# Sandwich block on one core: mixing moved into the pair loop, clearing of the pair rows moved into the attention

## Chip, cores and metric

The kernel runs on one core of a Trainium2 chip. The metric is the device time of one execution in microseconds (us); lower is better. Engines are named as in the profile: PE (matrix products), DVE (vector), ACT (activations), POOL (GpSimd) and SP (which only issues DMAs here). "SPq" and "POOLq" are their instruction queues.

## The reference

For x of shape (8, 512, 128), two residual layers, each `x + layernorm(f(layernorm(x)))`:

```
attention: 16 heads of 8, every token attends to its 13 neighbours (with a relative bias), then a projection
ffn:       h0 = mean over tokens @ ctx_w.T + ctx_b
           a GRU of width 1024 runs over the 512 tokens of each of the 8 sequences  -> hs
           routing = l2norm(hs as 8 experts x 128);  gram of the routing -> penalty
           scores = (1 - cos(expr, routing)) * (1 + penalty); top 2 of 8 experts, softmax weights
           out = sum over the 2 experts of w_e * down_e(silu(gate_e x) * up_e x) + shared expert
```

## The kernel before, in words

Four stages follow one another, each in one or two blocks of code; within a block every engine runs its own list, and semaphores order the engines.

**Set-up and attention** (L142 to L632). All 8 sequences go through a software pipeline: steps c = -3 to 7, of which c = 0 to 4 are a hardware loop and the others are unrolled. SP has a list of its own: after the loads of the start it does, for every sequence b, `store(b)` (L360: wait for `x2_done`, store x2; wait for `xn2_done`, store xn2), then waits for `max_read` and loads the next 1.5 MB part of the recurrent weights (`load_hh`, L307) from which DVE takes a maximum. At the end of its step DVE waits for that load, takes the maximum (`magnitude`, L466) and then waits until both stores have landed (L460, L461). After the last sequence, the weights are loaded once more and split into two f16 parts (L646 to L726).

**Recurrence** (L1126 to L1412). 512 steps, fully unrolled, 32 tiles of 16 steps. A step is 128 products of 32 rows by 384 columns (L1188) on PE, then a short chain on DVE and ACT. POOL stages the tokens: once a tile, at step 2, it writes `x_tile` (L1170, L1171). From tile 2 on the routing of an earlier tile is worked out on DVE, and `place_rows` (L1094) on POOL scatters the tile's rows by expert into `pairs_scratch` in DRAM with indirect DMAs (L1106). Rows that no token fills must be zero and carry a spare tag, so `pairs_scratch` (34560 rows of 128 numbers and a tag) is cleared first: SP issues this at the start of the recurrence, one DMA for the rows (L1153) and two for the 4-byte tags (L1157), and the first `place_rows` waits for `cleared_rows` (L1104).

**Pair tiles** (L1584 on). S = 78 tiles of 128 rows (55 of them from the first 24 token tiles, 23 from the last 8). For tile i: SP loads it (`load_pairs`, L1604), PE turns it (L1673), multiplies by gate and up (L1685), ACT and DVE form the hidden rows (L1780, `pairs_hidden` L1892), PE turns them (L1692), DVE copies them out of PSUM (`hidden_turned`, L1899), PE multiplies by down (L1703), ACT copies the result (`pairs_out`, L1786) and POOL scatters it to its tokens' places in `outs_scratch` (`send`, L1859). Rings: 8 loaded tiles (a load waits for the scatter of 8 tiles before), 4 output tiles (`pairs_out(i)` waits for the scatter of i-4).

**Mixing and the end.** For each of the 32 token tiles: SP loads its two expert rows back (`load_back`, L1613; ring of 8; tiles 24 to 31 need all 78 scatters), DVE mixes them (`mix`: L1910, L1912, L1915, L1917), ACT takes a root per group of tiles (`roots`, L1804), DVE makes `scales` (L1922, L1924), ACT applies them (`apply`, L1809), POOL adds the residual (`residual`, L1868), SP stores (`store`, L1623). Before, `mix(0..16)` stand in DVE's list at pair tiles 61 to 77, and the groups are 8, 8, 8, 4, 4. All residual adds stand in POOL's list behind all scatters. SP's list ends with loads 16 to 31, from load 24 on alternating with stores 0 to 7, then stores 8 to 31.

Of the kernel before, what the change touches and what calls it, by code (L numbers as in the profile page):

```python
# [14 lines left out]
P = 128  # L15
# [3 lines left out]
def sandwich(nc, x, qkv_w, qkv_b, rpb, proj_w, proj_b, w_ih, w_hh, expr_w, ctx_w, ctx_b,  # L19
# [29 lines left out]
    ALL_ROWS = ROWS[0] + ROWS[1]  # L49
    ROW_LEN = C + 1  # L50
    xn2_dram = nc.dram_tensor("xn2_scratch", (B, L, C), F32, kind="Internal").ap()
    pairs_dram = nc.dram_tensor("pairs_scratch", (ALL_ROWS, ROW_LEN), F32, kind="Internal").ap()
# [3 lines left out]
    with ctx:  # L56
# [42 lines left out]
        ones_8 = sb("ones_8", [P, NEXP])  # L99
        zero_row = sb("zero_row", [P, C])  # L100
        pair_tag = sb("pair_tag", [P, NT, 2], U32)
        head_of = sb("head_of", [P, HEADS])
# [29 lines left out]
        in_ready = sem("in_ready")  # L132
        bias_in = sem("bias_in")
        zeroed = sem("zeroed")
        consts = sem("consts")
# [6 lines left out]
        with nc.Block() as block:  # L142
# [23 lines left out]
            def _(pool):  # L166
# [5 lines left out]
                nc.gpsimd.memset(ones_8[:, :], 1.0)  # L172
                nc.gpsimd.memset(zero_row[:, :], 0.0)
                pool.wait_ge(zeroed, 4)
                nc.gpsimd.affine_select(out=ident[:, :], in_=ident[:, :], compare_op=ALU.not_equal, fill=1.0,
# [167 lines left out]
        with nc.Block() as block:  # L343
            @block.sync
            def _(sp):

                for t in range(TPS):
                    lo, hi = (NS if t == 0 else 0), (P - NS if t == TPS - 1 else P)
                    sp.dma_start(bias_win[lo:hi, t, :, :],
                                 bass.AP(tensor=rpb.tensor, offset=NS, ap=[[0, hi - lo], [2 * K - 1, HEADS], [1, K]])  # L350
                                 ).then_inc(bias_in, 16)
                for n in range(NS):
                    for row, t, col in ((n, 0, 2 * NS - n), (P - NS + n, TPS - 1, NS - 1 - n)):
                        sp.dma_start(bias_win[row:row + 1, t, :, :], rpb[:, col:col + K].unsqueeze(0)).then_inc(bias_in, 16)
# [11 lines left out]
                with sp.Fori(0, B - 1) as b:  # L366
# [387 lines left out]
        routes = sb("routes", [P, 2, WRAP, P])  # L754
        products = sb("products", [P, 4, P])
# [3 lines left out]
        spare_tag = old_bias[:, 0:ALL_ROWS // P].bitcast(U32)  # L759
        pair_rows = old_bias[:, 272:272 + 4 * ROW_LEN].rearrange("p (m s c) -> p m s c", m=2, s=2)  # L760
        assert ALL_ROWS // P <= 272
        old_spread = spread[:, :, :].rearrange("p j c -> p (j c)")
# [30 lines left out]
        tile_row = late(1, 2, max(SLOTS)).bitcast(U32)  # L793
        cleared_rows = sem("cleared_rows")
        routed = sem("routed")
# [86 lines left out]
        with nc.Block() as block:  # L882
            @block.gpsimd
            def _(pool):
                nc.gpsimd.memset(h_parts[:, :, :, :], 0.0).then_inc(cleared, 1)
                nc.gpsimd.iota(spare_tag, pattern=[[P, ALL_ROWS // P]], base=2 * TOK, channel_multiplier=1)
                nc.gpsimd.memset(x_parts[:, L + 1, :], 0.0)
# [206 lines left out]
        def place_rows(pool, m):  # L1094
# [8 lines left out]
            if m == 0:  # L1103
                pool.wait_ge(cleared_rows, 16 * 3)  # L1104
            for i in range(2):
# [20 lines left out]
        with nc.Block() as block:  # L1126
# [21 lines left out]
            @block.sync  # L1148
            def _(sp):
                for o in range(EARLY_W):  # L1150
                    load_expert(sp, o)

                sp.dma_start(pairs_dram.rearrange("(r p) c -> p r c", p=P)[:, :, 0:C],  # L1153
                             zero_row[:, :].unsqueeze(1).to_broadcast([P, ALL_ROWS // P, C])).then_inc(cleared_rows, 16)
                half = ALL_ROWS // P // 2
                for lo, hi in ((0, half), (half, ALL_ROWS // P)):
                    sp.dma_start(pairs_dram.rearrange("(r p) c -> p r c", p=P)[:, lo:hi, C:C + 1].bitcast(U32),  # L1157
                                 spare_tag[:, lo:hi].unsqueeze(2), allow_slow_non_contiguous=True).then_inc(cleared_rows, 16)
                for m in range(NT - 2):
                    load_rows(sp, m)  # L1160
# [416 lines left out]
        EARLY_MIX = S - MIX_AT  # L1577
        ROOT_AT = MIX_AT + GROUPS[0][1] + 2

# [4 lines left out]
        with nc.Block() as block:  # L1584
            @block.sync
            def _(sp):
# [38 lines left out]
                for i in range(S):  # L1625
                    load_pairs(i)
                    if i >= BACK_AT:
                        load_back(i - BACK_AT)
# [9 lines left out]
            def _(pe):  # L1638
# [48 lines left out]
                def turn_hidden(i):  # L1687
                    pe.wait_ge(pair_hid_done, i + 1)
                    if i >= 2:
                        pe.wait_ge(hidT_done, i - 1)  # L1690
                    for f in range(FC):
                        last = nc.tensor.transpose(psum[:, 4 + i % 2, f * P:(f + 1) * P], pair_hid[:, i % 2, f * P:(f + 1) * P], ident[:, :])  # L1692
                    last.then_inc(hidT_ps, 1)

                def pair_down(i):
                    pe.wait_ge(hidT_done, i + 1)
                    if i >= 2:
# [53 lines left out]
            def _(act):  # L1751
# [30 lines left out]
                def pairs_out(i):  # L1782
# [51 lines left out]
                for i in range(S):  # L1834
# [5 lines left out]
                    if i == 20:  # L1840
                        gap_exps()
                    if i == ROOT_AT:
                        roots(0)
                    if ROOT_AT + 2 <= i < ROOT_AT + 2 + GROUPS[0][1]:
                        apply(i - ROOT_AT - 2)
                pairs_out(S - 2)
                pairs_out(S - 1)
                for m in range(max(0, S - ROOT_AT - 2), GROUPS[0][1]):
                    apply(m)
                for g in range(1, len(GROUPS)):  # L1850
# [5 lines left out]
            def _(pool):  # L1856
# [15 lines left out]
                pool.wait_ge(penalty_part, 1)  # L1872
                nc.gpsimd.partition_all_reduce(pen[:, 1:2], pen[:, 0:1], P, RADD).then_inc(penalty_sum, 1)
                for i in range(S):
                    send(i)
                for m in range(NT):
                    residual(m)

            @block.vector
            def _(dve):  # L1880
# [83 lines left out]
                for i in range(S):  # L1964
                    pairs_hidden(i)
                    if i >= 1:
                        hidden_turned(i - 1)
# [8 lines left out]
                    if i == 23:  # L1976
                        mixing(dve)
                    if MIX_AT <= i:
                        mix(i - MIX_AT)
                    if i == ROOT_AT + 1:  # L1980
                        scales(0)
                hidden_turned(S - 1)
                for g in range(1, len(GROUPS)):
                    for m in range(max(EARLY_MIX, GROUPS[g][0]), GROUPS[g][1]):
                        mix(m)
# [28 lines left out]
```

## Time and profile before

| | us |
|---|---|
| median of 3 runs | 4049.34 (4034.24 to 4072.63) |
| the profiled execution | 4055.67 |
| its span, first to last instruction | 4053.9 |
| PE busy | 3743.7 (92%) |
| DVE busy | 2979.2 (73%) |
| ACT busy | 1785.1 (44%) |
| POOL busy | 352.1 (9%) |

The profile is one execution; all times in it count from the start of its span. Attention and the weights' split lie from 0 to about 522 us, the recurrence from there to about 3760, the shared expert and the pair tiles to about 4019, the end after that. A busy share is an average over these stages; a stage is read from its own stretch. "Idle <- X" says what ended an engine's idle time; "issue" means that nothing which the profile shows was waited for.

### The profile page before, as it was taken

How to read it: one execution, taken by the hardware profiler on the slowest of the kernel's cores; microseconds unless marked ns; L12 is line 12 of the kernel's file. 1: busy time of each engine (PE TensorE's matmuls, PEld its weight loads, DVE VectorE, ACT ScalarE, POOL GpSimd, SP SyncE). 2: the span in 40 equal slices, each digit the busy share in tenths (PEclk: the TensorE clock that was granted, in tenths of full speed). 3: DMA queues.
4: the chain of work that ended last, by engine and by line, in shares of the span. 5: the costliest groups of instructions: out<-in, count | busy, mean ns of one | idle time of the engine just before them, and what ended most of it. 6: DMA issues, size and time to landing. Idle time of an engine off the chain costs nothing. (4 is left out here: it accounts for less than half of the span.)

```text
span 4053.9 us, 180960 instructions
## 1 busy us (share of the span) xinstructions
PE 3743.7 (92%) x76056; PEld 2554.3 (63%) x76056; DVE 2979.2 (73%) x14317; ACT 1785.1 (44%) x6272; POOL 352.1 (9%) x654
## 2 busy tenths in 40 slices
PE   7999468999999999999999999999999999999885
PEld 5677445666666666666666666666666666666553
DVE  4878645777777777777777777777777777777645
ACT  1211333444444444444444444444444444444434
POOL 2111000000000000000000000000000000000144
PEclk9979789999999999999999999999999999999998
DMA  2111499000000000000000000000000000000223
GB/s 70 33 36 59 148 153 38 3 6 6 6 6 6 6 6 6 6 6 6 6 6 6 6 6 6 6 6 6 6 6 6 6 6 6 6 6 5 67 56 99
DMA packets 153884, 94.67 MB, mean 23 GB/s; under 512 B 51748, under 2 KB 144676, under 8 KB 153092
## 3 DMA queue, kind: packets, MB, share of 16 engines
q1 hardware_dynamic: 148548, 73.97, 9.3%
q8 instruction: 594, 9.73, 1.0%
q0 software_dynamic: 4544, 9.35, 0.7%
q14 instruction: 198, 1.62, 0.1%
HBM read 49.82 MB, written 33.46 MB: 21 GB/s over the span
## 5 line engine op out<-in xcount | busy, mean ns | idle before, releaser
L1188 PE MATMUL psum<-room,h_parts 128*32 128x384 f16 x65536 | 2840.8, 327 | 99.9 <-DVE h_parts L1317 45.3
L1188 PEld LDWEIGHTS psum<-room,h_parts 128*32 128x32 f16 x65536 | 1872.6, 97 | 1004.5 <-DVE h_parts L1317 334.8
L1279 DVE STREAM_TRANSPOSE turned<-psum 128x128 f32<-128x128 f32 x1024 | 311.7, 304 | 581.1 <-PE psum L1188 581.0
L1381 ACT ACTIVATE r_by<-gates 128x32 f32<-128x32 f32 x1024 | 253.8, 248 | 923.8 <-DVE gates L1258 923.7
L1305 DVE TENSOR_TENSOR_SCAN state<-w_by,h_terms 128x128 f32<-128x128 f32 x1024 | 435.5, 425 | 140.8 <-ACT h_terms L1387 1.3
L1390 ACT ACTIVATE h_parts<-state 128x32 f16<-128x32 f32 x1024 | 283.1, 276 | 503.4 <-DVE state L1305 503.4
L870 DVE CUSTOM_DVE_ANT_0 products<-routes 128x128 f32<-128x128 f32 x1855 | 479.4, 270 | 3.7 <-PEq L1126 1.6
L1297 DVE TENSOR_TENSOR_SCAN pre_n<-r_by,n_terms 128x96 f32<-128x96 f32 x1024 | 366.4, 358 | 27.4 <-ACT r_by L1381 1.9
L1258 DVE TENSOR_TENSOR gates<-turned 128x32 f32<-128x32 f32 x2048 | 362.9, 177 | 0.0
L1289 DVE STREAM_TRANSPOSE n_terms<-psum 128x128 f32<-128x128 f32 x1024 | 336.1, 328 | 0.0
L1387 ACT ACTIVATE h_terms<-pre_n 128x32 f32<-128x32 f32 x1024 | 270.0, 264 | 124.9 <-DVE pre_n L1297 2.4
L1384 ACT ACTIVATE w_by<-gates 128x32 f32<-128x32 f32 x1024 | 269.2, 263 | 79.7 <-DVE gates L1258 0.3
L1282 DVE STREAM_TRANSPOSE turned<-psum 128x128 f32<-128x128 f32 x1024 | 297.2, 290 | 0.0
L1196 PE MATMUL psum<-w_ih_s,x_now 128*32 128x256 f16 x6160 | 267.4, 275 | 22.5 <-POOL x_now L1145 15.3
L1145 POOL COPY x_now<-xs_room 128x32 f16<-128x32 f16 x257 | 79.0, 308 | 2365.4 <-PE psum L1196 2355.3
L1317 DVE SCALAR_TENSOR_TENSOR h_parts<-state 128x32 f16<-128x32 f32 x1024 | 218.7, 214 | 17.6
L1196 PEld LDWEIGHTS psum<-w_ih_s,x_now 128*32 128x32 f16 x6160 | 173.1, 97 | 67.2 <-POOL x_now L1145 15.8
L1399 ACT COPY history<-h_parts 128x128 f16<-128x128 f16 x512 | 161.2, 315 | 57.8 <-ACT h_parts L1390 6.0
L1400 ACT ACTIVATE h_terms<-state 128x64 f32<-128x64 f32 x512 | 165.4, 323 | 0.0
L870 DVE DVE_READ_ACCUMULATOR2_ANT gram_now<- 128x1 f32 x1855 | 153.7, 83 | 0.0
L1401 ACT COPY h_terms<-state 128x64 f32<-128x64 f32 x512 | 153.4, 300 | 0.0
L553 PEld LDWEIGHTS psum<-head_of,room 128*128 128x128 f32 x832 | 119.3, 224 | 29.1 <-issue 22.4
(237 smaller groups left out, 2724.7 us busy)
## 6 DMA issues: line engine op xcount, KB each, us to landing
xs_room<-in_L_ffn_gru_w_hh_dram SPq DMA_DIRECT2D x16, 1536.0 KB, 7.0
pairs_scratch<-zero_row SPq DMA_DIRECT2D x1, 17280.0 KB, 112.9
room<-pairs_scratch SPq DMA_DIRECT2D x78, 64.5 KB, 1.8
bias_win<-xn_scratch SPq DMA_DIRECT2D x64, 64.0 KB, 2.3
room<-outs_scratch SPq DMA_DIRECT2D x32, 128.0 KB, 2.4
room<-in_L_attn_x_dram SPq DMA_DIRECT2D x8, 256.0 KB, 5.4
x_scratch<-room SPq DMA_DIRECT2D x8, 256.0 KB
xn_scratch<-room SPq DMA_DIRECT2D x8, 256.0 KB
```

Source lines behind the costliest of these rows:

```text
L870: return nc.vector.tensor_tensor_reduce(products[:, k % 4, :], a, b_, 1.0, 0.0, ALU.mult, ALU.add, gram_now[:, e, k:k + 1])
L1188: last = nc.tensor.matmul(psum[32 * j:32 * j + 32, bank_of(k, half), 0:3 * P], h_parts[:, q, c, :], w_hh_s[:, s, half, 4 * c + j, :, :].re ...
L1196: last = nc.tensor.matmul(psum[32 * j:32 * j + 32, columns, 0:2 * P], x_now[:, :], w_ih_s[:, s, j, place:place + 2, :].rearrange("p g r -> ...
L1258: return nc.vector.tensor_tensor(gates[:, half, g, :], by_part[:, :, 2 * q + 1], by_part[:, :, 2 * q], ALU.subtract)
L1279: nc.vector.transpose(turned[:, half, 0, :], gate_bank(k, half, 0)).then_inc(r_turned[half], 1)
L1282: nc.vector.transpose(turned[:, half, 1, :], gate_bank(k, half, 1)).then_inc(z_turned[half], 1)
L1289: nc.vector.transpose(n_terms[:, :, here, 0:2].rearrange("p q k s -> p k q s"), gate_bank(k, half, 2)).then_inc(bank_free[half], 1)
L1297: nc.vector.tensor_tensor_scan(row(pre_n[:, half, :, :]), row(r_by[:, half, :, :]), row(n_terms[:, q, here, :]), 0.0, ALU.mult, ALU.add).t ...
L1305: nc.vector.tensor_tensor_scan(row(state[:, here, :]), row(w_by[:, half, :, :]), row(h_terms[:, here, :]), 0.0, ALU.mult, ALU.add).then_in ...
L1384: nc.scalar.activation(w_by[:, half, :, 2], gates[:, half, 1, :], ACT.Sigmoid, scale=by_neg_unscale).then_inc(w_done[half], 1)
L1387: nc.scalar.activation(h_terms[:, here, 0], pre_n[:, half, :, 2], ACT.Tanh, scale=by_unscale).then_inc(n_done[half], 1)
L1390: nc.scalar.activation(part(h_parts[:, 1 - q, half * HALF:(half + 1) * HALF, :], 2 * (1 - q) + 1), by_chunk(state[:, here, 3]), ACT.Copy, ...
```

## The change

- The clearing leaves the recurrence. It is cut into 7 pieces of 38 blocks of 128 rows (the last has 42); each is one DMA of rows and one of tags. The piece of 42 is issued in the attention behind the first loads, the other six in SP's loop behind the load of the next weight part, for b = 0 to 5. The tags get a tile of their own, whose iota moves from the block ahead of the recurrence to the set-up; `products` moves onto `exprT`.
- In the pair loop, mixing starts at pair tile 60 and takes 24 token tiles in 18 pair tiles (one, one, two, and so on); the loads back go in step. From pair tile 60 on, ACT (`late_turned`) instead of DVE copies the turned hidden rows. Groups are 12, 12, 4, 4; the first group's 12 tiles are applied on ACT two per pair tile.
- POOL does a residual add behind each of the scatters 72 to 75, one apiece; the other 28 follow the last scatter.
- SP's list after the pair loop: the loads up to 23, stores 0 to 5, loads 24 to 31, stores 6 to 31.

```diff
+                def clear(at, n):
+                    sp.dma_start(pairs_by_block[:, bass.ds(at, n), 0:C],
+                                 zero_row[:, :].unsqueeze(1).to_broadcast([P, n, C])).then_inc(cleared_rows, 16)
+                    sp.dma_start(pairs_by_block[:, bass.ds(at, n), C:C + 1].bitcast(U32),
+                                 spare_tag[:, bass.ds(at, n)].unsqueeze(2),
+                                 allow_slow_non_contiguous=True).then_inc(cleared_rows, 16)
+                clear((FILLS - 1) * fill, blocks - (FILLS - 1) * fill)
+                with sp.Fori(0, B - 2) as b:
+                    store(b)
+                    sp.wait_ge(max_read, b + 1)
+                    load_hh(sp, 0, b + 1).then_inc(max_in[0], 16)
+                    clear(b * fill, fill)
+                with sp.Fori(B - 2, B - 1) as b:
                     store(b)
                     sp.wait_ge(max_read, b + 1)
                     load_hh(sp, 0, b + 1).then_inc(max_in[0], 16)
...
-                sp.dma_start(pairs_dram.rearrange("(r p) c -> p r c", p=P)[:, :, 0:C],
-                             zero_row[:, :].unsqueeze(1).to_broadcast([P, ALL_ROWS // P, C])).then_inc(cleared_rows, 16)
-                half = ALL_ROWS // P // 2
-                for lo, hi in ((0, half), (half, ALL_ROWS // P)):
...
-        GROUPS = [(0, 8), (8, 16), (16, 24), (24, 28), (28, 32)]
+        GROUPS = [(0, 12), (12, FIRST), (FIRST, 28), (28, 32)]
-        MIX_AT = SLOTS[0] + 6
+        MIX_AT = SLOTS[0] + 5
+        def mixed_by(i):
+            return 0 if i < MIX_AT else FIRST * (i + 1 - MIX_AT) // (S - MIX_AT)
+        def loaded_by(i):
+            return 0 if i < BACK_AT else min(FIRST, 4 * (i + 1 - BACK_AT) // 3)
...
-                for m in range(S - BACK_AT, NT):
+                for m in range(loaded_by(S - 1), FIRST):
                     load_back(m)
-                    if m >= FIRST:
-                        store(m - FIRST)
-                for m in range(NT - FIRST, NT):
+                for m in range(6):
+                    store(m)
+                for m in range(FIRST, NT):
+                    load_back(m)
+                for m in range(6, NT):
                     store(m)
...
+                def late_turned(i):
+                    act.wait_ge(hidT_ps, i + 1)
+                    act.wait_ge(pair_ps, i - 1)
+                    nc.scalar.copy(hidT[:, i % 2, :], psum[:, 4 + i % 2, 0:FC * P]).then_inc(hidT_late, 1)
...
+                early = 0
                 for i in range(S):
                     send(i)
-                for m in range(NT):
+                    if i < S - 2 and early < applied_by(i - 2):
+                        residual(early)
+                        early += 1
+                for m in range(early, NT):
                     residual(m)
```

## Rows read from the trace of the kernel before

**Rows 1.** Windows view: us, busy time (instructions) of each engine, PE clock, DMA share, GB/s.
```profile
520.00:680.00 160.00, 115.50 (x2292) 72.70 (x2294) 74.59 (x373) 47.54 (x174) 3.46 (x11) 0.87 1.20 120
...
1000.00:1100.00 100.00, 97.94 (x2295) 65.91 (x2290) 77.92 (x413) 48.91 (x183) 5.46 (x13) 1.00 0.02 6
```
**Rows 2.** Timeline of POOL, 520 to 900: start, duration, instruction, idle before it.
```profile
538.49 0.35 POOL L1170 COPY x_tile<-xs_room 128x128 f16<-128x128 f16 x1 [13.75 <-PE psum L851]
...
693.69 0.37 POOL L1170 COPY x_tile<-xs_room 128x128 f16<-128x128 f16 x1 [12.91 <-PE psum L851]
...
892.95 0.37 POOL L1170 COPY x_tile<-xs_room 128x128 f16<-128x128 f16 x1 [12.74 <-PE psum L851]
```
**Rows 3.** Waits of PE, 520 to 700: total us, times, longest.
```profile
PE psum L1188 <- issue: 33.5, 11, 4.2
```
**Rows 4.** DMA view: the instruction queue's packets, 560 to 620, then 1000 to 1100.
```profile
q8 instruction: 6, 0.10, 0.9%
...
q8 instruction: 18, 0.29, 1.2%
```
**Rows 5.** Timeline of SP's issues, 520 to 1000.
```profile
525.41 0.43 SPq L1153 DMA_DIRECT2D pairs_scratch<-zero_row  x1
525.89 127.98 SPq L1157 DMA_DIRECT2D pairs_scratch<-bias_win  x2
```
**Rows 6.** The page's DMA issues: count, KB each, median us to landing.
```profile
xs_room<-in_L_ffn_gru_w_hh_dram SPq DMA_DIRECT2D x16, 1536.0 KB, 7.0
pairs_scratch<-zero_row SPq DMA_DIRECT2D x1, 17280.0 KB, 112.9
```
**Rows 7.** Timeline of SP's issues at the end, 4003 to 4054.
```profile
4003.83 17.55 SPq L1613 DMA_DIRECT2D room<-outs_scratch  x10
4026.93 0.64 SPq L1623 DMA_DIRECT2D out_dram<-room  x1
...
4035.91 15.93 SPq L1623 DMA_DIRECT2D out_dram<-room  x25
```
**Rows 8.** Timeline of POOL at the end: scatters 72 and 77, then the residual adds.
```profile
4008.45 0.99 POOL L1859 DMA_INDIRECT outs_scratch<-room  x1 [1.41 <-ACT room L1786]
...
4018.50 0.96 POOL L1859 DMA_INDIRECT outs_scratch<-room  x1 [0.70 <-ACT room L1786]
4026.45 10.62 POOL L1868 TENSOR_TENSOR room<-room 128x128 f32<-128x128 f32 x24 [6.99 <-issue]
```
**Rows 9.** Groups by line, POOL: count, busy us, mean ns, idle before and releaser.
```profile
L1171 POOL TENSOR_SCALAR x_tile<-xs_room 128x128 f16<-128x128 f16 x32 | 19.0, 595 | 7.5 <-issue 7.5
```
**Rows 10.** Timeline of SP's issues in the attention, 300 to 415.
```profile
346.89 0.40 SPq L307 DMA_DIRECT2D xs_room<-in_L_ffn_gru_w_hh_dram  x1
366.49 0.37 SPq L362 DMA_DIRECT2D x_scratch<-room  x1
...
388.60 0.40 SPq L307 DMA_DIRECT2D xs_room<-in_L_ffn_gru_w_hh_dram  x1
400.79 0.37 SPq L362 DMA_DIRECT2D x_scratch<-room  x1
...
411.96 0.39 SPq L307 DMA_DIRECT2D xs_room<-in_L_ffn_gru_w_hh_dram  x1
```
**Rows 11.** Timeline of DVE at the attention's end, 404 to 436.
```profile
408.33 3.46 DVE L466 TENSOR_REDUCE w_max<-xs_room 128x1 f32<-128x1024 f32 x3
```
**Rows 12.** Timeline of DVE in the pair loop, 3977 to 3980.
```profile
3977.12 0.42 DVE L1892 TENSOR_TENSOR room<-room,psum 128x256 f32<-128x256 f32 x1 [1.41 <-ACT room L1780]
3977.46 0.42 DVE L1899 COPY room<-psum 128x256 f32<-128x256 f32 x1
...
3979.29 0.42 DVE L1892 TENSOR_TENSOR room<-room,psum 128x256 f32<-128x256 f32 x1
```
**Rows 13.** Timeline of DVE after the pair loop, 4021 to 4024: first operations of two mixes.
```profile
4021.40 0.34 DVE L1910 SCALAR_TENSOR_TENSOR room<-room 128x128 f32<-128x128 f32 x1
...
4022.72 0.32 DVE L1910 SCALAR_TENSOR_TENSOR room<-room 128x128 f32<-128x128 f32 x1
```

More of the change, by code:

```diff
@@ L133, in sandwich @@
         bias_in = sem("bias_in")
+        cleared_rows = sem("cleared_rows")
         zeroed = sem("zeroed")
@@ L364, in store @@
                     sp.dma_start(xn2_dram[bass.ds(b, 1)].rearrange("b (t p) c -> p (b t) c", p=P), xn2).then_inc(xn2_stored, 16)
-                with sp.Fori(0, B - 1) as b:
+                blocks = ALL_ROWS // P
+                fill = blocks // FILLS
+                pairs_by_block = pairs_dram.rearrange("(r p) c -> p r c", p=P)
+                def clear(at, n):
[11 more added lines that the diff above has]
+                with sp.Fori(B - 2, B - 1) as b:
                     store(b)
@@ L754, in sandwich @@
         routes = sb("routes", [P, 2, WRAP, P])
-        products = sb("products", [P, 4, P])
+        products = exprT[:, 0:4 * P].rearrange("p (k d) -> p k d", k=4)
         gram_now = sb("gram_now", [P, NEXP, NSHIFT + 2])
@@ L1573, in sandwich, with applied_by @@
         f_root, f_scale, f_shift = (old_routes[:, i * NT:(i + 1) * NT] for i in range(2, 5))
-        GROUPS = [(0, 8), (8, 16), (16, 24), (24, 28), (28, 32)]
+        GROUPS = [(0, 12), (12, FIRST), (FIRST, 28), (28, 32)]
         BACK_AT = SLOTS[0] - 1 + NX
-        MIX_AT = SLOTS[0] + 6
-        EARLY_MIX = S - MIX_AT
-        ROOT_AT = MIX_AT + GROUPS[0][1] + 2
+        MIX_AT = SLOTS[0] + 5
[3 more added lines that the diff above has]
+            return 0 if i < BACK_AT else min(FIRST, 4 * (i + 1 - BACK_AT) // 3)
+        ROOT_AT = next(i for i in range(S) if mixed_by(i) >= GROUPS[0][1]) + 1
+        APPLY_AT = ROOT_AT + 1
+        def applied_by(i):
+            return 0 if i < APPLY_AT else min(GROUPS[0][1], 2 * (i + 1 - APPLY_AT))
+        assert applied_by(S - 1) == GROUPS[0][1]
+        hidT_late = sem("hidT_late")
         def turned_bank(o):
@@ L1626, in _ @@
                     load_pairs(i)
-                    if i >= BACK_AT:
-                        load_back(i - BACK_AT)
-                for m in range(S - BACK_AT, NT):
+                    for m in range(loaded_by(i - 1), loaded_by(i)):
+                        load_back(m)
+                for m in range(loaded_by(S - 1), FIRST):
                     load_back(m)
-                    if m >= FIRST:
-                        store(m - FIRST)
-                for m in range(NT - FIRST, NT):
+                for m in range(6):
+                    store(m)
+                for m in range(FIRST, NT):
+                    load_back(m)
+                for m in range(6, NT):
                     store(m)
@@ L1695, in pair_down @@
                 def pair_down(i):
-                    pe.wait_ge(hidT_done, i + 1)
+                    if i < MIX_AT:
+                        pe.wait_ge(hidT_done, i + 1)
+                    else:
+                        pe.wait_ge(hidT_late, i + 1 - MIX_AT)
                     if i >= 2:
@@ L1841, in _ @@
                         gap_exps()
+                    if i > MIX_AT:
+                        late_turned(i - 1)
                     if i == ROOT_AT:
                         roots(0)
-                    if ROOT_AT + 2 <= i < ROOT_AT + 2 + GROUPS[0][1]:
-                        apply(i - ROOT_AT - 2)
+                    for m in range(applied_by(i - 1), applied_by(i)):
+                        apply(m)
                 pairs_out(S - 2)
+                late_turned(S - 1)
                 pairs_out(S - 1)
-                for m in range(max(0, S - ROOT_AT - 2), GROUPS[0][1]):
-                    apply(m)
                 for g in range(1, len(GROUPS)):
@@ L1977, in _ @@
                         mixing(dve)
-                    if MIX_AT <= i:
-                        mix(i - MIX_AT)
                     if i == ROOT_AT + 1:
                         scales(0)
-                hidden_turned(S - 1)
-                for g in range(1, len(GROUPS)):
-                    for m in range(max(EARLY_MIX, GROUPS[g][0]), GROUPS[g][1]):
+                    for m in range(mixed_by(i - 1), mixed_by(i)):
+                        mix(m)
+                scales(1)
+                for g in range(2, len(GROUPS)):
+                    for m in range(*GROUPS[g]):
                         mix(m)
```

19 lines of the change are left out of this document (9 added, 10 removed).

## The prediction

> **What bounds the kernel now.** I read the windows first. In an undisturbed stretch of the recurrence PE is busy 97.94 of 100 us with 2295 products; so nearly all of the kernel is PE's, and only the stretches where PE falls short can give anything. The stretch from 520 to 680 falls short: 160 us for 2292 products, at a DMA share above 1 and a granted clock of 0.87 on average [rows 1]. POOL's timeline gives the same loss end to end: the staging at step 2 of a tile comes at 538.49, 693.69 and (two tiles on) 892.95, so the first tile takes 155.2 us and the next two 99.6 each [rows 2].
>
> Then the waits of PE: 33.5 us of its idle time ahead of the recurrent products ended with "issue", eleven gaps of up to 4.2 us, waiting for no partner [rows 3]. The DMA view says what was short: the instruction queue delivers 18 packets in 100 us undisturbed, one per 5.6 us, but 6 in 60 us in this stretch, one per 10 us [rows 4]. PE's list is unrolled and needs its packets at the first rate. What fills the DMA engines is SP's clearing, issued at 525.41 [rows 5]; its rows land 112.9 us later [rows 6], and the tags carry on to about 680. So the clearing does not hide beside the recurrence: it starves PE of instructions.
>
> Last the end. SP issues its last 25 stores in 15.93 us without a gap, 0.64 each, until 4051.84; the span ends 2.1 us later [rows 7]. So SP's list sets the end, and it had stood still before store 0 at 4026.93 because POOL's first residual add came only at 4026.45, after 6.99 us of "issue" behind the last scatter [rows 8].
>
> **The change, part by part.**
>
> *Clearing out of the recurrence.* The first tile loses 155.2 - 99.6 = 55.6 us. Not all is the clearing's: in that tile POOL also stands 7.5 us before its first L1171 [rows 9], which stays. A step takes 99.6/16 = 6.2 us, so PE would come to the staged tokens at 538.5 + 6.2 = 544.7 and find them at 547 (538.84, the pause of 7.5 and two short operations): about 3 us remain. Gain 52.5. Bounds: 33.5 below (the gaps alone [rows 3]), 60 above (160 us against 100 for the same products). I take 52.5, since it is measured from tile to tile.
>
> *Clearing into the attention.* One piece is 38 x 64 KB = 2432 KB; at 17280 KB in 112.9 us [rows 6] that is 15.9 us. Tags: rows landed at 638, all was over at 680, so 34560 tags took some 42 us, and 4864 take 5.9. A piece thus holds the queue 21.8 us, behind a weight part that takes 7.0 [rows 6]. And SP itself is held: the first tag DMA and its twin kept it 127.98 us [rows 5], so whatever stands behind a piece in SP's list waits it out. Behind it stand `store(b+1)`, then the next weight load. Take the step from 346.89: the piece is done at 346.89 + 28.8 = 375.7, while the x2 store was wanted at 366.49; it is 9 us late. DVE asks for it only at the end of its step, near 388.60 [rows 10]: 13 us of cover, cost nothing. If that cover went, each microsecond more would be paid in every step. The piece of 42 has 80 us of empty queue before the first store: nothing.
>
> The last piece has no cover, for the steps of the drained pipeline are short. Behind the load at 388.60 it is done at 417.4; the stores wanted at 400.79 and after land about then, and DVE wants them at 408.33 + 3.46 = 411.8 [rows 10, 11]. DVE is 5.6 us late, with a store's own microsecond 6.5, and all that follows (the last maximum, the weights' split) with it. Bounds: 0 (at twice the rate, done by 406.5), 11 (a fifth slower). I take 6.5, the rate of the only row there is. A slower instruction queue should not matter here, because PE's loop in the attention is short and gives its list time; the cover would be gone if PE showed "issue" gaps there.
>
> *Iota and tile places.* One short POOL instruction moves from one chain to another: below the last digit.
>
> *The pair loop.* A pair tile takes 3979.29 - 3977.12 = 2.17 us, DVE's two operations 0.34 each [rows 12], a mix 4022.72 - 4021.40 = 1.32 [rows 13]. After: 0.34 + 1.33 x 1.32 = 2.10 of 2.17 on DVE, so it just fits; a tile with two mixes (2.98) runs 0.8 late and the next two, at 1.66, give it back, while DVE idled 1.41 before its product [rows 12], which is the leeway. ACT takes over a copy that DVE does in 0.42 and is half idle. The loads back keep pace with the mixes, with one pair tile less of lead; one that lands late is in the bound. Cost 0, bounds 0 to 3.
>
> *Scatters and adds on POOL.* The 6.99 us pause ahead of the first add moves to behind scatter 72, and scatters 73 to 77 are queued behind it. Scatter 72 ends at 4009.4; pause to 4016.4; then four adds at 0.44 and five scatters at 1.26 (0.96 and a gap of 0.3): the last ends at 4024.5 instead of 4019.46, 5.0 us late [rows 8]. `pairs_out(77)` waits for scatter 73, 4 tiles before, until about 4019.3; no other pair tile is held.
>
> *SP's list at the end.* Before, load 24 was issued by 4021.38, and 39 issues followed from 4026.93 on. After, it waits for the last scatter until about 4025.9; then 8 loads at 0.6 (4030.7), 26 stores at 0.64 (4047.2), and 2.1 to the end: 4049.3 against 4053.9. Mixing, applying and adding the last 8 tiles (8 x 1.32 and two rounds of roots) is done some 18 us after load 24, just ahead of their stores. Gain 4.5; bounds: 9 (no pause among the scatters), -3 (DVE does not fit).
>
> **Sum.** -52.5 + 6.5 - 4.5 = -50.5 us, from 4055.67 to 4005. The profiled execution was 6.3 above the median of the three runs; set against the median, 4049.3 - 50.5 gives **3999 us**.
>
> **Rivals.**
>
> *The gaps are not the clearing's.* They could be the start of the recurrence itself: code run for the first time, a clock granted at 0.87 [rows 1]. Then the first tile keeps its 155 us, the rest nets +2, and the time is 4051. Against it: the gaps, the thin instruction queue and the clearing begin and end together, and 512 unrolled steps are all code run for the first time, without gaps later. The Trainium skill ("Runtime: NRT & Kernel Launch", Instruction fetch mechanics) speaks for this rival: it has the sequencer stream a long list by itself, the cost of a block's boundary mostly hidden. By that rule the gaps would not be fetches, and the time would be this rival's. The trace disagrees while other queues are full [rows 3, 4]. Chance 0.12.
>
> *SP's list becomes the bound of the attention* (slower). The pieces hold SP, and the stores that DVE waits for stand behind them. With 13 us of cover, a piece may take up to 34.7 us. At 2.5 times my 21.8, five steps lose 54.5 - 34.7 = 19.8 each and the last 6.5 + 32.7: 138 us, against 57 gained: 4130. It decides from about twice my rate on. For it: one DMA of 4-byte tags per piece, SP held as before [rows 5]. Against it: the rate I use was measured while the queue was shared with PE's instructions. Chance 0.05.
>
> *POOL pauses at every turn* between add and scatter, not once. Three more pauses of 7 us among the last scatters: 4020. Against it: L1171 stood 7.5 us once in 32 times, though two scatters lie between its calls from tile 2 on [rows 9]. Chance 0.08.
>
> *The mixing does not fit* its 18 pair tiles: a few microseconds, inside the range.
>
> **How the numbers follow.** My forecast has 0.75. Its range: best -60 + 0 - 9 = -69 (3980), worst -33.5 + 11 + 3 = -19.5 (4030). Two in ten may lie outside; the forecast's ends and the third rival are within 3978 to 4030. Within 1% (some 40 us, about what a measurement of this kernel can tell from no change) means above 4009: 0.12 for the first rival, 0.08 for the third, and 0.08 of my own forecast, in which the gain is nearer 33 than 60. Slower: 0.05. Faster: the remaining 0.67.
>
> **What would show it.** Right: a first tile of about 102 us; no "issue" gaps ahead of L1188 at its start; the instruction queue at one packet per 5 to 6 us from 530 on; a last x2 store late by several us at the end of the attention and the recurrence starting some 6 us later; DVE's steps in the loop as long as before; a pause of 7 us behind scatter 72 and only there; SP's stores back to back until the end, with the last scatter 5 us late. Wrong: a first tile still near 155 us; waits of DVE for stores in every attention step; pair tiles longer than 2.2 us from tile 60 on.

## Result, and the profile after

| | before | after |
|---|---|---|
| median, us | 4063.83 (20 runs) | 4019.89 (20 runs) |
| profiled execution | 4055.67 | 4035.13 |
| its span | 4053.9 | 4033.4 |

The ratio is 0.9895, 95% interval 0.9868 to 0.9922: faster by 43.9 us, interval 32 to 54. Forecast were 3999 and a gain of 50.5. Over 20 runs the kernel before stands at 4063.8 and not at the 4049.3 of three, which is 14.5 of the 21 us by which the time was missed; the other 6.6 are the gain's. One run of before, at 4406.17, was a slow one, and the ratio is taken without it. The lowest runs, 4033.95 and 3990.20, lie as far apart as the medians: 43.75 us.

One thing has to be known before the two profiles are laid side by side. In the attention, the profiles show long stretches at the lower of TensorE's two levels (1.2 GHz, granted clock 0.50), whether the kernel clears there or in the recurrence: in some executions none, in others up to three. The windows view of after, just before, in and behind one (us, busy time and count of each engine, PE clock, DMA share, GB/s):

```profile
43.20:80.70 37.50, 27.73 (x125) 21.47 (x125) 16.82 (x28) 5.89 (x8) 6.05 (x7) 1.00 1.01 159
80.70:118.20 37.50, 37.50 (x143) 31.30 (x142) 13.29 (x32) 2.17 (x3) 3.24 (x4) 0.50 0.00 0
118.20:155.70 37.50, 37.32 (x245) 29.24 (x245) 28.86 (x81) 7.48 (x12) 9.29 (x10) 1.00 0.03 8
```

And the same view of before, where PE was busy 34 of 37.5 us at the full clock ahead of it:

```profile
171.00:208.50 37.50, 34.19 (x220) 26.19 (x221) 31.73 (x82) 9.15 (x13) 5.83 (x7) 1.00 0.17 56
208.50:246.00 37.50, 37.50 (x142) 31.30 (x142) 16.50 (x45) 2.06 (x4) 2.89 (x4) 0.50 0.02 7
```

In one such stretch PE gets 143 products done, against 245 at the full clock, so it costs some 37.5 x (1 - 143/245) = 15.6 us, an estimate. Two variants below, equal to the changed kernel up to the first staging and without such a stretch, reach it at 528.67 and 529.21, which makes 15.0 to 15.2 us for each of after's three. The profile of before has one; the recurrence starts 35.72 us later in after (its first staging at 574.21, before at 538.49 [rows 2]), and about 30 of that are the two more stretches.

**The first tile.** POOL's timeline of after, the stagings that answer to [rows 2]:

```profile
574.21 0.36 POOL L1181 COPY x_tile<-xs_room 128x128 f16<-128x128 f16 x1 [13.35 <-PE psum L869]
581.76 0.65 POOL L1182 TENSOR_SCALAR x_tile<-xs_room 128x128 f16<-128x128 f16 x1 [7.19 <-issue]
...
677.58 0.37 POOL L1181 COPY x_tile<-xs_room 128x128 f16<-128x128 f16 x1 [12.90 <-PE psum L869]
...
876.50 0.37 POOL L1181 COPY x_tile<-xs_room 128x128 f16<-128x128 f16 x1 [12.75 <-PE psum L869]
```

It takes 103.37 us where it took 155.20. The 33.5 us of "issue" ahead of the recurrent products [rows 3] are gone from PE's waits (540 to 690: total, times, longest). The longest that is left, 18.3 us for POOL's staged tokens, is two waits: 15.4 us ahead of the recurrence's first product, which before had too (15.3), and 2.9 us in the first tile, behind POOL's pause:

```profile
PE psum L1207 <- POOL x_now L1162: 18.3, 2, 15.4
```

Where the 51.8 us of the tile went, its windows show, from staging to staging, first before and then after:

```profile
538.49:693.69 155.20, 113.59 (x2272) 72.36 (x2273) 75.96 (x386) 48.26 (x181) 3.25 (x10) 0.89 1.13 100
...
574.21:677.58 103.37, 98.50 (x2272) 66.02 (x2273) 75.44 (x386) 48.48 (x181) 3.29 (x10) 0.98 0.01 3
```

For the same 2272 products PE stood idle 41.6 us before and 4.9 after, and it was busy 15.1 us longer before, at a granted clock of 0.89 against 0.98. So standing still made 36.7 of the 51.8 us, and the products between them, at the lower clock, the other 15. That the gaps are waits for instructions is seen in the trace's DMA records: of the 13 gaps of more than 1 us in that tile, each ends 1.1 to 1.7 us after a 16 KB packet of the instruction queue has landed, and in 12 of them PE had already stopped when it landed.

The windows view, 160 us from the recurrence's start on and an undisturbed stretch later, holds 3462 products where [rows 1] had 2292; and the DMA view gives the instruction queue 10 packets in 60 us (595 to 655) where [rows 4] had 6:

```profile
555.70:715.70 160.00, 150.46 (x3462) 100.39 (x3466) 113.71 (x574) 74.11 (x270) 5.95 (x18) 0.97 0.03 10
1000.00:1100.00 100.00, 97.92 (x2292) 66.21 (x2294) 78.08 (x413) 48.79 (x184) 5.67 (x14) 1.00 0.02 6
```

```profile
q8 instruction: 10, 0.16, 1.2%
```

**The attention's end.** SP's issues with the last piece, where [rows 10] had a load, two stores and a load. The piece's tag DMA holds SP for 14.49 us; the x2 store then takes another 9.26 to issue, so the xn2 store goes out at 442.83, 25.2 us behind the load:

```profile
417.59 0.40 SPq L311 DMA_DIRECT2D xs_room<-in_L_ffn_gru_w_hh_dram  x1
418.19 0.37 SPq L375 DMA_DIRECT2D pairs_scratch<-zero_row  x1
418.77 14.49 SPq L377 DMA_DIRECT2D pairs_scratch<-spare_tag  x1
433.52 9.26 SPq L366 DMA_DIRECT2D x_scratch<-room  x1
442.83 0.50 SPq L368 DMA_DIRECT2D xn_scratch<-room  x1
```

DVE's timeline there: it has taken its maximum (as in [rows 11]) and then waits 6.37 us for that store to land.

```profile
437.33 3.46 DVE L487 TENSOR_REDUCE w_max<-xs_room 128x1 f32<-128x1024 f32 x3
447.16 0.69 DVE L416 TENSOR_TENSOR room<-psum,proj_bias 128x512 f32<-128x512 f32 x1 [6.37 <-DMA xn_scratch<-room]
```

No other step of the attention shows this wait. The page's DMA issues give a piece's rows 23.3 us to land, behind the weight part:

```profile
pairs_scratch<-zero_row SPq DMA_DIRECT2D x6, 2432.0 KB, 23.3
...
pairs_scratch<-zero_row SPq DMA_DIRECT2D x1, 2688.0 KB, 24.7
```

**The end.** DVE's timeline in the pair loop: its product `pairs_hidden` (L1935) comes 2.97 us after the one before where two mixes lie between, then 1.67 and 2.40, so most of what a tile with two mixes takes is given back by the next ones. From the product of pair tile 60 to that of tile 77 it takes 41.21 us, against 39.04 before:

```profile
3964.66 0.42 DVE L1935 TENSOR_TENSOR room<-room,psum 128x256 f32<-128x256 f32 x1 [0.33 <-ACT room L1813]
...
3967.63 0.42 DVE L1935 TENSOR_TENSOR room<-room,psum 128x256 f32<-128x256 f32 x1
...
3969.30 0.42 DVE L1935 TENSOR_TENSOR room<-room,psum 128x256 f32<-128x256 f32 x1
...
3971.70 0.42 DVE L1935 TENSOR_TENSOR room<-room,psum 128x256 f32<-128x256 f32 x1 [0.66 <-ACT room L1813]
```

POOL's timeline from scatter 72 on, against [rows 8]: the pause stands behind it, and only there.

```profile
3988.14 1.04 POOL L1898 DMA_INDIRECT outs_scratch<-room  x1 [1.29 <-ACT room L1819]
3996.14 0.44 POOL L1907 TENSOR_TENSOR room<-room 128x128 f32<-128x128 f32 x1 [6.96 <-issue]
3996.78 1.20 POOL L1898 DMA_INDIRECT outs_scratch<-room  x1 [0.19 <-issue]
...
4003.22 0.96 POOL L1898 DMA_INDIRECT outs_scratch<-room  x1 [0.31 <-issue]
4004.20 8.30 POOL L1907 TENSOR_TENSOR room<-room 128x128 f32<-128x128 f32 x20
4018.59 1.79 POOL L1907 TENSOR_TENSOR room<-room 128x128 f32<-128x128 f32 x4 [6.09 <-ACT room L1847]
4024.70 1.69 POOL L1907 TENSOR_TENSOR room<-room 128x128 f32<-128x128 f32 x4 [4.33 <-ACT room L1847]
```

SP's issues at the end, against [rows 7]:

```profile
3996.61 9.28 SPq L1649 DMA_DIRECT2D out_dram<-room  x6
4006.21 3.96 SPq L1639 DMA_DIRECT2D room<-outs_scratch  x8
4010.21 17.43 SPq L1649 DMA_DIRECT2D out_dram<-room  x26
```

SP's last issue ends at 4027.64 and its wait for the stores to land at 4029.3; the span ends 5.8 us behind the last issue, not 2.1. The chain of waits ends on POOL's own queue, with its last adds:

```profile
4024.70 1.27 POOL room L1907 x3
4025.98 0.41 POOLq L1610
```

What follows is POOL's closing drain, which no view lists as work: in the trace's records it runs from 4025.82 to 4033.16. In before it ran from 4046.34 to 4053.70, and SP's list ended at 4053.5, so the two hid each other.

**The account** of the two profiles: the recurrence's start is 35.7 us later (DVE's wait, 6.4; the other 29 come near the 30 to 31 estimated for two stretches of low clock), the first tile 51.8 shorter, tiles 1 to 30 together 5.3 shorter, from there to scatter 60 0.3 shorter, and from scatter 60 to the end 1.2 longer (74.91 against 73.74). That gives 20.5, the difference of the spans; with as many stretches in both it would be about 50.

### The profile page after: what moved, and what is told of

It reads as the page before. It is cut to its first block and busy times, and to the rows that moved or that the text cites. A ratio compares the mean times of both kernels' runs of the same rounds, so it can differ in the third digit from the quotient of the medians.

```text
span 4033.4 us, 180986 instructions
## 1 busy us (share of the span) xinstructions
PE 3762.1 (93%) x76056; PEld 2582.8 (64%) x76056; DVE 2973.6 (74%) x14297; ACT 1788.8 (44%) x6289; POOL 351.2 (9%) x654
## 5 line engine op out<-in xcount | busy, mean ns | idle before, releaser
L888 DVE CUSTOM_DVE_ANT_0 exprT<-routes 128x128 f32<-128x128 f32 x1855 | 478.0, 270 | 3.7 <-PEq L1143 1.6
L1308 DVE TENSOR_TENSOR_SCAN pre_n<-r_by,n_terms 128x96 f32<-128x96 f32 x1024 | 365.9, 357 | 22.9 <-ACT r_by L1392 1.9
L1207 PE MATMUL psum<-w_ih_s,x_now 128*32 128x256 f16 x6160 | 264.3, 274 | 18.3 <-POOL x_now L1162 18.3
L574 PEld LDWEIGHTS psum<-head_of,room 128*128 128x128 f32 x832 | 136.0, 251 | 33.7 <-issue 27.0
## 6 DMA issues: line engine op xcount, KB each, us to landing
pairs_scratch<-zero_row SPq DMA_DIRECT2D x6, 2432.0 KB, 23.3
```

The source lines that it names most:

```text
L888: return nc.vector.tensor_tensor_reduce(products[:, k % 4, :], a, b_, 1.0, 0.0, ALU.mult, ALU.add, gram_now[:, e, k:k + 1])
L1207: last = nc.tensor.matmul(psum[32 * j:32 * j + 32, columns, 0:2 * P], x_now[:, :], w_ih_s[:, s, j, place:place + 2, :].rearrange("p g r -> ...
L1308: nc.vector.tensor_tensor_scan(row(pre_n[:, half, :, :]), row(r_by[:, half, :, :]), row(n_terms[:, q, here, :]), 0.0, ALU.mult, ALU.add).t ...
```

## Experiments

The kernel before was run again beside each set of variants; its medians there are 4059.38, 4048.01 and 4061.07 us, and each ratio is to the one of its own set. Where one execution alone was profiled, stretches of the trace are compared and not its time.

**The clearing alone.** The kernel before, with the clearing's part of the change and nothing of the tail's.

```diff
+                clear((FILLS - 1) * fill, blocks - (FILLS - 1) * fill)
...
+                    clear(b * fill, fill)
...
-                sp.dma_start(pairs_dram.rearrange("(r p) c -> p r c", p=P)[:, :, 0:C], ...
```

> The kernel before with the clearing alone moved (pieces in the attention, tags' tile, products on exprT); mixing, copies, adds and stores as before. My theory: all of the gain is the clearing's. The first tile of the recurrence takes 103 us (before 155), DVE's wait for the late stores at the end of the attention is there (6 us), and the pair loop and the end are as before, 45 us from scatter 72 to the end of the span; the ratio to the kernel before is 0.989 (0.986 to 0.992). Rival, the end gives its share: then this kernel is 4 to 5 us short of the changed one, 0.990 to 0.991, and shows it between scatter 60 and the end. Rival, the clearing in the attention makes the clock fall more often there: then its runs show a lower mean clock than those with the clearing in the recurrence after the starved stretch is set aside.

Measured: 4020.69 us against 4059.38, ratio 0.9896 (0.9866 to 0.9926). The first tile took 101.37 us, and PE's waits there (540 to 690) hold no "issue":

```profile
PE psum L1207 <- POOL x_now L1162: 18.1, 2, 15.4
PE psum L1199 <- DVE h_parts L1328: 1.6, 8, 0.3
```

The clearing alone gives the whole gain: its ratio is that of the whole change (0.9895), and scatter 60 to the end takes 74.01 us, against 73.74 before and 74.91 after. The rival on the clock finds no support: if clearing in the attention brought more stretches of low clock, the runs would spread upwards, but the lowest runs of before and after lie 43.75 us apart, and the highest of after, 4041.03, lies 41.9 us below the second highest of before, 4082.95.

**The tail alone.** The kernel before, with everything in the pair loop and behind it, and the clearing left in the recurrence.

```diff
-        MIX_AT = SLOTS[0] + 6
+        MIX_AT = SLOTS[0] + 5
...
+                    if i < S - 2 and early < applied_by(i - 2):
+                        residual(early)
+                        early += 1
```

> The kernel before with the clearing left where it was and only the pair loop and the end changed (24 mixes in 18 pair tiles, late copies on ACT, four adds behind scatters, stores reordered). My theory: the first tile stays at 155 us, the pause of 7 us stands behind scatter 72, and the time from scatter 60 to the end is within 1.5 us of the kernel before, because the end is POOL's: its last add and what it drains after it, not SP's list; ratio 0.998 to 1.002. Rival, as I predicted: the end is 4 to 5 us shorter, ratio 0.999.

Measured: 4047.96 against 4059.38, ratio 0.9981 (0.9957 to 1.0005): nothing that can be told from no change. Scatter 60 to the end took 75.89 us, 2.1 more than before and not within the 1.5 expected; an end 4 to 5 us shorter, the rival, it is not. The gaps are back, in PE's waits from 510 to 730:

```profile
PE psum L1188 <- issue: 32.3, 13, 4.9
PE psum L1196 <- issue: 2.1, 1, 2.1
```

Its first tile is 146.77 us and not the 155 expected. Each of its 12 gaps of about 1 us or more, too, ends 1.0 to 2.0 us after an instruction packet has landed. The "issue" gaps ahead of L1196 are 2.1 us here and 7.2 in the first profile of before: the clearing's price differs between executions.

**The tags stay.** After, with the rows cleared in the attention and the 4-byte tags in the recurrence as before.

```diff
-                    sp.dma_start(pairs_by_block[:, bass.ds(at, n), C:C + 1].bitcast(U32), ...
...
+                for lo, hi in ((0, half), (half, ALL_ROWS // P)):
+                    sp.dma_start(pairs_dram.rearrange("(r p) c -> p r c", p=P)[:, lo:hi, C:C + 1].bitcast(U32), ...
```

> The changed kernel with the rows cleared in the attention, but the 34560 tags written by two DMAs at the start of the recurrence, as before. If any full DMA queue starves PE, whatever its bytes: the tags hold the queue some 45 us, PE loses about 40 percent of it (60 of 160 us before), and the first tile takes 115 to 122 us with issue gaps of 12 to 18 us in sum. If it is the bytes of the rows (150 GB/s against 3 of the tags) that starve PE: the first tile takes 103 us and there are no gaps.

Measured, in one profiled execution: first tile 113.41 us, 10 above the changed kernel's and between the two forecasts, as are its gaps. PE's gaps from 540 to 690, and SP's issue of the tags:

```profile
PE psum L1200 <- issue: 8.3, 3, 3.5
```

```profile
537.61 21.31 SPq L1169 DMA_DIRECT2D pairs_scratch<-spare_tag  x2
```

138 KB of tags (34560 x 4 bytes) starve PE of 8.3 us, less than the 12 to 18 expected of them; the last landed at 585.5, 34 us into the tile. By the tail alone's 32.3 the 17.7 MB of rows add some 24, an estimate, for no run clears the rows alone there. In the trace of before, where the rows landed at 638 and only tags were left behind them, the windows are:

```profile
560.00:640.00 80.00, 56.97 (x1141) 35.74 (x1142) 40.05 (x203) 24.14 (x93) 1.24 (x4) 0.89 1.19 144
640.00:680.00 40.00, 28.65 (x565) 17.49 (x566) 16.71 (x86) 10.20 (x40) 0.56 (x2) 0.87 1.35 11
```

PE did 14.3 products a microsecond beside rows at 144 GB/s and 14.1 beside tags at 11 GB/s, where it does 22.9 undisturbed [rows 1]. While it lasts, a queue full of small elements holds PE back as much as one full of bytes does.

**Clearing early.** After, with pieces 4 and 5 moved from the loop to behind the first loads, so that the last loop steps issue none.

```diff
+                for piece in (4, 5):
+                    clear(piece * fill, fill)
-                with sp.Fori(0, B - 2) as b:
+                with sp.Fori(0, B - 4) as b:
```

> The changed kernel with three of the seven pieces (118 blocks) behind the first loads of the attention and the other four for b = 0 to 3, so that none stands ahead of the last stores. My theory: DVE's wait for a store after its last-but-one maximum goes from 6.4 us to none, nothing else moves, and the recurrence starts 6.4 us earlier than in the changed kernel against the same clock; 0.16 percent. Rival, the piece only moves the wait: 118 blocks hold the queue some 70 us from 51 on and the first x2 store, at about 133 to 148, waits.

Measured: 3990.41 against 4059.38, ratio 0.9870 (0.9821 to 0.9919). DVE's waits at the attention's end (380 to 420) no longer have the 6.4 us for the xn2 store (`xn_scratch`); the first line below is the last maximum's, 8.9 us before and 8.8 after:

```profile
DVE w_max L489 <- DMA x_scratch<-room: 8.8, 1, 8.8
DVE room L407 <- PE psum L587: 3.5, 4, 1.0
DVE rstd L329 <- ACT std L522: 0.7, 2, 0.4
```

Its first staging came at 522.86, in an execution without a whole stretch of low clock. The next kernel, equal to the changed one up to there and without a whole stretch too, has it at 528.67: 5.8 us, the price of the last piece. The three pieces at the start cost nothing that shows there. The time alone could not tell this kernel from the changed one, whose ratio 0.9895 lies inside its interval.

**The last adds on DVE.** After, with the residual adds of tiles 24 to 31 on DVE, so that POOL's list and its drain end earlier.

```diff
-                for m in range(early, NT):
+                for m in range(early, FIRST):
...
+                def late_add(m):
+                    dve.wait_ge(normed, m + 1)
+                    nc.vector.tensor_tensor(x2_in[:, m, :], acc[:, m, :], x2_in[:, m, :], ALU.add).then_inc(y_late, 1)
```

> The changed kernel with the last eight residual adds on DVE instead of POOL, so that POOL's list ends with the add of tile 23. Theory: in the changed kernel the end is POOL's, whose closing drain ends 6.8 us after its last add while SP's last store has long landed; then with the adds off POOL the end is SP's, and from scatter 72 to the end it takes 41 us instead of 45.2. Rival, SP's list or the chain of mixes sets the end in either kernel: 44.5 to 45.5.

Measured, in one profiled execution: scatter 72 to the end 42.25 us, against 45.25; the five profiles with the changed kernel's end lie between 45.16 and 46.03. POOL's last adds, then SP's last stores:

```profile
3959.32 8.30 POOL L1911 TENSOR_TENSOR room<-room 128x128 f32<-128x128 f32 x20
```

```profile
3965.32 18.28 SPq L1653 DMA_DIRECT2D out_dram<-room  x26
```

SP's last issue ends at 3983.60 and the span at 3985.48, while POOL's drain was over at 3974.40. Now SP's list does set the end, and the gain from it is there: the drain was what had taken its place.

**No adds among the scatters.** After, with all adds behind the last scatter and loads 24 to 31 ahead of all stores.

```diff
-                for m in range(6):
-                    store(m)
...
-                    if i < S - 2 and early < applied_by(i - 2):
-                        residual(early)
-                        early += 1
```

> The changed kernel with no add among the scatters (all 32 behind the last), and SP's loads 24 to 31 ahead of all stores. Theory: the pause of 7 us among the scatters is what makes the last scatter late and so the last mixes; without it scatters 72 to 77 take 10 us (15.1 in the changed kernel), the pause stands once behind scatter 77, load 24 comes 12.5 us after scatter 72 (18.1), and from scatter 72 to the end it takes about 42 us (45.2). Rival, the pause costs nothing because the stores or POOL's own adds set the end: 45 or more.

Measured, in one profiled execution: scatters 72 to 77 take 11.28 us (15.08 in the changed kernel), 72 to the end 42.13. The pause stands where it stood before the change:

```profile
3955.02 0.96 POOL L1896 DMA_INDIRECT outs_scratch<-room  x1 [1.12 <-ACT room L1817]
3963.00 13.75 POOL L1905 TENSOR_TENSOR room<-room 128x128 f32<-128x128 f32 x32 [7.03 <-issue]
```

Four early adds, with six stores ahead of the last loads, thus cost 3 us rather than gaining any: they bring the pause in among the scatters, which the loads and mixes of the last 8 tiles wait for. What of the 3 us is the order of SP's list is not shown, since both were changed together.

**The tile's place alone.** The kernel before, with `products` on `exprT`: does the place of that tile explain the 0.1 to 0.2 us by which every later recurrence tile is shorter?

```diff
-        products = sb("products", [P, 4, P])
+        products = exprT[:, 0:4 * P].rearrange("p (k d) -> p k d", k=4)
```

> The kernel before with one edit: products on exprT, so that all tiles behind it in SBUF move. In the kernels with this edit a tile of the recurrence takes 99.14 to 99.19 us from tile 2 on, in the two without it 99.26 and 99.32. If the places of the tiles make that difference: 99.19 or less. If it is something else (what the DMA queue or POOL does in the recurrence, or chance): 99.26 or more.

Measured, in one profiled execution: 99.260 us a tile, as with the tail alone (99.262) and near before (99.316); the changed kernel (99.139) and the five above that clear at least the rows in the attention lie between 99.139 and 99.185. So it isn't this tile's place. First tile 147.93 us.

**All repairs together.** Clearing early; the pause taken by a small POOL add behind scatter 69, where the scatters have leeway; all adds behind the scatters, the last 8 on DVE; loads ahead of stores; the last 8 stores issued by ACT.

```diff
+                for piece in (4, 5):
+                    clear(piece * fill, fill)
...
+                    if i == 69:
+                        nc.gpsimd.tensor_tensor(pen[:, 3:4], ones_8[:, 0:1], ones_8[:, 0:1], ALU.add)
...
+                for m in range(FIRST, NT):
+                    act.wait_ge(y_late, m + 1 - FIRST)
+                    act.dma_start(token_rows(out, m), x2_in[:, m, :]).then_inc(y_stored, 16)
```

> The changed kernel with what the runs point to: three pieces of the clearing ahead (as in the early variant), POOL's pause taken behind scatter 69 by a small add of its own, no other add among the scatters, loads 24 to 31 ahead of all stores, the last eight adds on DVE, the last eight stores issued by ACT. Theory: no wait for a store at the end of the attention (6.4 us), scatters 70 to 77 catch up so that from scatter 72 to 77 it takes 10 to 11 us, and from scatter 72 to the end 34 to 37 us instead of 45.2; in all 15 us less than the changed kernel at the same clock, ratio 0.985 to 0.986 to the kernel before. Rival, the pause behind scatter 69 holds the loads of later pair tiles or the copies out, so the pair loop gets longer by as much: from scatter 60 to the end as in the changed kernel, 75 us.

Measured: 3989.37 against 4048.01, ratio 0.9849 (0.9799 to 0.9898). Scatters 72 to 77 took 8.19 us, less than expected, since those held up by the pause run close together; 72 to the end 33.96. Because the pause has moved ahead of 72, scatter 60 to the end is the fair measure: 67.44, against 74.91. POOL's timeline:

```profile
3951.30 0.18 POOL L1924 TENSOR_TENSOR room<-ones 128x1 f32<-128x1 f32 x1 [6.93 <-issue]
...
3963.60 4.96 POOL L1914 TENSOR_TENSOR room<-room 128x128 f32<-128x128 f32 x12
```

No pause comes ahead of the adds now, although eight scatters lie between.

**Side by side with the changed kernel**, on one chip.

> The changed kernel once more, on the same chip as the version with all repairs. Theory (the changed kernel still pays about 6.4 us at the end of the attention and some 11 us behind scatter 72): ratio to the kernel before 0.988 to 0.991, and 14 to 18 us above the version with all repairs where both show the same number of half-clock stretches. Rival (the repairs only looked well in executions with fewer half-clock stretches): the two agree within 4 us at an equal number of stretches.

> The version with all repairs, side by side with the changed kernel. Theory: ratio to the kernel before 0.984 to 0.987; first staging 5.5 to 7 us earlier than the changed kernel's at an equal number of half-clock stretches, and 32 to 36 us from scatter 72 to the end against 45. Rival: no more than 4 us below the changed kernel at an equal number of stretches.

Measured: the changed kernel 4008.20 (ratio 0.9885, 0.9848 to 0.9923), the repaired one 3990.76 (0.9832, 0.9798 to 0.9867). Between runs of the same granted clock the difference is 12.0 us (3991.82 and 3979.84, at 0.980) and 13.7 (4004.31 and 3990.65, at 0.977), less than the 14 to 18 expected. But an equal mean clock is not an equal number of stretches, and the two profiled executions have three and two, so a pair at an equal number is not shown. From scatter 60 to the end the profiles take 74.90 and 67.11 us, so 7.8 of the difference come from the end; the first staging comes 20.2 us earlier (574.18 and 553.97), which with one stretch of about 15 us less leaves some 5, near the last piece's 5.8. This version's median is 17.4 us under the changed kernel's beside it, though the two ratios' intervals still overlap.

## Why the prediction came out

**Clearing out of the recurrence (-52.5): right, but sized on a dear execution.** The gaps were PE starved of instructions, and they left with the clearing; the tile measured 103.4 against the 102 expected. The lower bound, "the gaps alone", left out 7.2 us of gaps ahead of L1196 and the 15 us by which the products between the gaps ran slower. But the profile of before that I had was at the expensive end: two more kernels that clear in the recurrence show 146.8 and 147.9 us where it shows 155.2. Against those the gain is some 44 us. This is the larger of the two terms that make the forecast of the gain too high; the end, below, is the other.

**Clearing into the attention (+6.5): right.** 6.37 us of wait, at the place named; 5.8 when the piece is moved. Executions without a stretch of low clock agree: the first staging comes at 521.97 with the clearing in the recurrence (the tail alone), and at 528.67 and 529.21 with it in the attention (the last adds on DVE, no adds among the scatters). Counting the queue by bytes and tags, with the stores behind it in SP's list, gave it to within a microsecond. The loop's pieces cost nothing, as said: there, SP holds the x2 store 6 us in its issue without DVE waiting for it.

**Tile places (below the last digit): not quite.** From tile 2 on, every tile is about 0.1 us shorter in all kernels that clear in the attention, 3 us over 30 tiles. It isn't the place of `products`; which other detail it is stays open.

**The pair loop (0, bound 3): in its bound.** Scatters 60 to 72 take 29.66 us instead of 28.27. A pair tile from 60 to 77 takes 2.42 us on average, over the 2.2 that was named as a sign of being wrong, but it took 2.30 before: the 2.17 was read from one tile.

**POOL's pause and the late scatter: right.** One pause of 6.96 us behind scatter 72; 72 to 77 take 15.08 instead of 10.05, the 5.0 forecast.

**"So SP's list sets the end" (-4.5): wrong.** The step read SP's end and the span's, 2.1 us apart, and took the first for the cause. POOL's closing drain of 7.35 us ended within 0.2 us of SP's list, hidden. The change pulls SP's list in, to 41.2 us behind scatter 72 (4029.3), just as forecast, but leaves POOL the last adds, so the drain sets the end: 72 to the end 45.25 against 45.47, where 41 was forecast. With the adds on DVE it is 42.25.

**The rivals.** That the gaps belong to the start of the recurrence is refuted by the clearing alone and the tail alone. By the Trainium skill's rule cited there ("Runtime: NRT & Kernel Launch", Instruction fetch mechanics), that a block's boundary is mostly hidden, the first tile would have stayed at its 147 to 155 us; it holds in these traces when the DMA queues are idle (no "issue" gap in the first tile of after), and not beside the clearing (13 such gaps in that of before). SP's list never bounded the attention beyond the last step. POOL paused once, not at every turn; the small add behind scatter 69 shows that a pause once taken is not taken again behind eight more scatters.

The sum, then: -44 for the first tile, +6.4, +1.2, -3 for the later tiles, about -39, beside the measured 43.9 (32 to 54).

## What to carry to other kernels

A big DMA beside an unrolled instruction list is not free, even if no engine waits for its data: look for "issue" gaps and a thin instruction queue, and put the transfer where the engines run loops or the queue is empty, ahead of nothing that is waited for. When two lists end together at the close of a kernel, shortening one shows the other; read every engine's last record, the closing drain too, before giving the end to one. Size a gain on more than one execution where one profile can be a dear one.

## What the runs showed of the hardware that was not expected

- Tags of 4 bytes, 138 KB in all, cost PE 8.3 us of missing instructions. In the four profiles with such gaps (before, the tail alone, the tags, the tile's place) each of the 39 of about 1 us or more in the first tile ends 1.0 to 2.0 us after an instruction packet has landed.
- POOL's closing drain takes 7.3 us in after (4025.82 to 4033.16), where the last adds end at 4026.4, and counts in the span when nothing else is later. In the variants with another end it took 7.9 to 11.7 us.
- POOL pauses 6.8 to 7.7 us once, at its first add among or behind the scatters, in all twelve profiles, and not after every indirect DMA; at the first L1171 of the recurrence, right behind a copy, it pauses 6.9 to 8.5 us. The Trainium skill ("GPSIMD Engine Reference", 2.1 Instruction dispatch) gives 5.95 us for the first call of a freshly loaded routine; the pauses here are 0.8 to 2.6 us longer, and no run here shows what is loaded in them.
- The attention has zero to three long stretches at 1.2 GHz (granted clock 0.50), some 15 us each: zero, one and two in the profiles that clear in the recurrence, zero to three in those that clear in the attention. What decides their number stays open.
